# Convolution taps that read the PSUM bank and accumulate in place, with SiLU on two heads at once

**Trace summary.** How to read it: one execution, slowest core, us unless ns; L and a number is a source line. 1 busy time by engine, 2 the same in 40 slices (tenths; PEclk the granted TensorE clock), 3 DMA queues, 4 the chain that set the end, 5 groups by cost and what they waited for, 6 DMA issues and landing times.

```text
span 4138.7 us, 150629 instructions
## 1 busy us (share of the span) xinstructions
PE 3760.6 (91%) x58148; PEld 3082.0 (74%) x58148; DVE 2841.4 (69%) x7473; ACT 2661.3 (64%) x8737; POOL 1091.7 (26%) x971
## 2 busy tenths in 40 slices
PE   2899999999999999999999999999999999999985
PEld 2677777777777777777777777777777777777774
DVE  5567677666677766677766767766667766767743
ACT  2766676666676666677666677666677666667641
POOL 0123232223232223232222232222232132322222
PEclk9999999999999999999999999999999999999997
DMA  2000000000000000000000000000000000000000
GB/s 80 2 5 7 8 3 7 8 7 8 7 5 6 7 8 8 8 5 5 8 7 8 7 5 5 8 8 8 8 5 5 8 7 8 7 8 3 7 5 6
DMA packets 25174, 34.77 MB, mean 8 GB/s; under 512 B 4962, under 2 KB 23778, under 8 KB 24162
## 3 DMA queue, kind: packets, MB, share of 16 engines
q1 hardware_dynamic: 24418, 24.54, 1.8%
HBM read 16.15 MB, written 8.39 MB: 6 GB/s over the span
## 4 chain that ended last, share of the span: by engine, by line
PE 61%; DVE 19%; issue 8%; ACT 6%; DVEq 1%; POOL 0%; ACTq 0%; POOLq 0%
PE bank L597 9%; PE bank L772 8%; PE bank L750 6%; DVE acc L1065 5%; PE bank L626 5%; PE bank L793 4%; PE bank L650 4%; PE bank L678 3%; PE bank L722 3%; PE bank L668 2%; DVE vt L1187 2%; PE bank L734 2%; PE bank L620 2%; ACT MA L887 2%; PE bank L707 2%
## 5 line engine op out<-in xcount | busy, mean ns | idle before, releaser
L1065 DVE SCALAR_TENSOR_TENSOR acc<-raw,cw,acc 128x256 f32<-128x256 f32 x2304 | 1104.8, 531 | 55.8 <-ACT acc L810 31.5
L597 PE MATMUL bank<-xT,wq 128*128 128x262 f32 x3072 | 815.0, 397 | 3.4 <-ACT bank L835 2.1
L597 PEld LDWEIGHTS bank<-xT,wq 128*128 128x128 f32 x3072 | 546.7, 192 | 101.1 <-issue 9.9
L810 ACT ACTIVATE raw<-bank 128x262 f32<-128x262 f32 x768 | 298.8, 389 | 374.1 <-PE bank L597 346.7
L1025 POOL TENSOR_SCALAR_AFFINE_SELECT MA<-MA 128x512 f32<-128x512 f32 x128 | 80.3, 637 | 1206.5 <-DVE MA L1175 1206.3
L810 ACT ACTIVATE acc<-bank,cw 128x256 f32<-128x256 f32 x768 | 361.5, 471 | 0.0
L772 PE MATMUL bank<-wgu,xqT 128*128 128x352 f32 x1024 | 334.3, 470 | 0.4 <-issue 0.2
L1191 DVE TENSOR_TENSOR oo<-bank,oo 128x512 f32<-128x512 f32 x128 | 88.3, 690 | 316.7 <-PE bank L734 315.0
L414 POOL TENSOR_TENSOR qy<-qy,qm 128x704 f32<-128x704 f32 (+1 forms) x96 | 148.4, 1545 | 595.0 <-DVE qm L412 595.0
L650 PE MATMUL bank<-qk 128*128 128x128 f32 x2048 | 279.8, 286 | 17.8 <-DVE ks L1168 17.5
L678 PEld LDWEIGHTS bank<-W,XX 32*32 32x32 f32 x16384 | 169.2, 105 | 164.5 <-issue 155.8
(11 more groups left out here) (162 smaller groups left out, 8089.4 us busy)
## 6 DMA issues: line engine op xcount, KB each, us to landing
xin<-in_L_attn_x_dram SPq DMA_DIRECT2D x32, 256.0 KB, 2.7
out_dram<-x SPq DMA_DIRECT2D x32, 256.0 KB, 2.1
wq<-in_L_attn_W_qkvz_dram SPq DMA_DIRECT2D x2, 2048.0 KB
wo<-in_L_attn_W_out_dram SPq DMA_DIRECT2D x1, 1024.0 KB
qk<-in_L_ffn_w_down_dram SPq DMA_DIRECT2D x1, 704.0 KB
qk<-in_L_ffn_w_gate_dram SPq DMA_DIRECT2D x1, 640.0 KB
qk<-in_L_ffn_w_up_dram SPq DMA_DIRECT2D x1, 640.0 KB
cst<-in_constants_dram SPq DMA_DIRECT2D x1, 272.0 KB
```

The source lines that it names most:

```text
L597: last = pe.matmul(ps[:, 0:NB * (HALO + P)], wq[:, k, col:col + D], xT[:, par, k, :, :], start=(k == 0), stop=(k == CB - 1))
L810: return act.activation(dst, src, ACT.Copy, **kw)
L1065: dve.scalar_tensor_tensor(out=a, in0=raw[:, j % RAW, :, k:k + P], scalar=cw[:, j, k:k + 1], in1=a, op0=ALU.mult, op1=ALU.add).then_inc(co ...
```

**Timings so far.**

- time, median of 3 runs: 4137.39 us (4135.65 to 4142.62)
- profiled execution: its time: 4140.39 us
- profiled execution: its span: 4138.7 us
- PE (TensorE matmul) busy: 3760.6 us, 91%
- DVE (VectorE) busy: 2841.4 us, 69%
- ACT (ScalarE) busy: 2661.3 us, 64%
- POOL (GpSimd) busy: 1091.7 us, 26%
- chain that ended last: PE 61%, DVE 19%, issue 8%, ACT 6%
- SiLU of the convolution, 768 calls of 128x256: 184.9 + 92.1 = 277.0 us, 412 ns each

**Reference program.**

```python
qkvz = (x @ W_qkvz).reshape(Bx, Tx, HK, 2 * DK + 2 * ratio * DV)     # 8 heads, DK = DV = 128
q, k, v, z = jnp.split(qkvz, [DK, 2 * DK, 2 * DK + ratio * DV], axis=3)
mixed = jnp.concatenate([q.reshape(Bx, Tx, -1), k.reshape(Bx, Tx, -1), v.reshape(Bx, Tx, -1)], axis=-1)
xc = jnp.swapaxes(mixed, 1, 2)
conv = lax.conv_general_dilated(xc, conv_w, (1,), [(3, 0)], dimension_numbers=('NCH', 'OIH', 'NCH'),
                                feature_group_count=CONV_DIM)        # one filter of 4 taps per channel
conv = jnp.swapaxes(jax.nn.silu(conv), 1, 2)
qc, kc, vc = jnp.split(conv, [KEY_DIM, 2 * KEY_DIM], axis=-1)
# then: l2 norms of q and k, the chunked delta rule, a gated rms norm with silu(z), @ W_out,
# layer norm; fp4 quantised gate/up/down feed-forward, layer norm
```

**Patch.**

`raw` and `acc` go. ScalarE writes the scaled last tap straight from the bank to `qk` or `vv`, and no longer frees the bank; VectorE reads the other three taps from the bank, adds in place in `qk` or `vv`, and its last tap frees the bank. SiLU works in place on two heads with one instruction. `vv` gets a second half, as `qk` has. In the order of steps, taps 1 and 2 of a pair of heads now stand together in one group, the `sumsq` steps get groups of their own, and `FILLERS` is another string of the same 115 slots.

```diff
@@ groups_a
-        if m >= 1:
-            even.append(("tap", m - 1, 1))
-            odd.append(("tap", m - 1, 2))
+        if m >= 1 and not (m % 2 == 1 and 5 <= m <= H + 3):
+            even += [("tap", m - 1, 1), ("tap", m - 1, 2)]
         odd.append(("tap", m, 0))
...
+        out += [even, odd]
         if m % 2 == 0 and 4 <= m <= H + 2:
-            even.append(("sumsq", m // 2 - 2, 0))
-            odd.append(("sumsq", m // 2 - 2, 1))
-        out += [even, odd]
+            out[-1] += [("tap", m, 1), ("tap", m, 2)]
+            out += [[("sumsq", m // 2 - 2, 0)], [("sumsq", m // 2 - 2, 1)]]
...
-FILLERS = ("c,,c,a,,,,a,ac,ca,a,,cac,,,aa,,c,caa,,,c,a,ca,aac,cc,a,,,,ac,,,a,,a,,"
-           ",a,,ca,aa,,,cacacaaa,a,,ac,,,ac,,ca,cc,,,,a,,c,c,,a,,cc,,c,,aaa,,a,")
+FILLERS = ("ca,,c,,,,,,caaca,a,a,c,a,c,c,aa,,a,ca,,a,ca,aca,aacc,a,c,,a,ca,,c,,a,,,a,"
+           "a,,,,a,a,a,,a,aa,c,aacaaaca,acc,c,,a,cc,,,,a,c,,ca,a,,,,a,a,a,,,ca,cc,a,a")
...
-        raw = sb("raw", [P, RAW, NB, HALO + P])
-        acc = sb("acc", [P, RAW, NB, P])
...
-        vv = sb("vv", [P, H, NB, P])
+        vv = sb("vv", [P, 2, H, NB, P])
...
+        def mixed(par, j, n=1):
+            return qk[:, par, j:j + n, :, :] if j < 2 * H else vv[:, par, j - 2 * H:j - 2 * H + n, :, :]
@@ ScalarE
                 if kind == "act":
                     m = step[1]
-                    act.wait_ge(*tapped(t, 2 * m + 1, HALO - 1))
-                    for j in (2 * m, 2 * m + 1):
-                        dst = qk[:, par, j, :, :] if j < 2 * H else vv[:, j - 2 * H, :, :]
-                        act.activation(dst, acc[:, j % RAW, :, :], ACT.Silu).then_inc(silu_done.sem, 1)
-                    return
-                if kind == "conv":
-                    act.wait_ge(*tapped(t, step[1] - RAW, HALO - 1))
-                    act.wait_ge(*silu_done.at(t, 2 * (step[1] // 2 - 1)))
+                    for x in RA.to_wait([("conv", j) for j in (2 * m, 2 * m + 1)]):
+                        act.wait_ge(*RA.read(t, x))
+                    act.activation(mixed(par, 2 * m, 2), mixed(par, 2 * m, 2), ACT.Silu).then_inc(silu_done.sem, 1)
+                    return
...
-                    copy(raw[:, j % RAW, :, :], src)
-                    ins = copy(acc[:, j % RAW, :, :], src[:, :, HALO:], scale=cw[:, j, HALO:HALO + 1])
+                    copy(mixed(par, j)[:, 0], src[:, :, HALO:], scale=cw[:, j, HALO:HALO + 1]).then_inc(conv_scaled.sem, 1)
+                    return
@@ VectorE
                         if k == 0:
-                            dve.wait_ge(*RA.read(t, ("conv", j)))
+                            dve.wait_ge(*conv_scaled.at(t, j + 1))
                         else:
                             dve.wait_ge(*tapped(t, j, k - 1))
-                        a = acc[:, j % RAW, :, :]
-                        dve.scalar_tensor_tensor(out=a, in0=raw[:, j % RAW, :, k:k + P], scalar=cw[:, j, k:k + 1], in1=a,
-                                                 op0=ALU.mult, op1=ALU.add).then_inc(conv_done.sem, 1)
+                        ps, free = RA.to_read(("conv", j))
+                        src = ps[:, 0:NB * (HALO + P)].rearrange("p (b t) -> p b t", b=NB)
+                        a = mixed(par, j)[:, 0]
+                        dve.scalar_tensor_tensor(out=a, in0=src[:, :, k:k + P], scalar=cw[:, j, k:k + 1], in1=a,
+                                                 op0=ALU.mult, op1=ALU.add).then_inc(conv_tapped.sem if k < HALO - 1 else free, 1)
```

More of the change, by code:

```diff
@@ L39 @@
 TIE_DOWN = 1.0 + 2.0 ** -22
-RAW = 4
 GATE_STEPS = 19
@@ L139, in spine @@
     return out
-FILLERS = ("c,,c,a,,,,a,ac,ca,a,,cac,,,aa,,c,caa,,,c,a,ca,aac,cc,a,,,,ac,,,a,,a,,"
-           ",a,,ca,aa,,,cacacaaa,a,,ac,,,ac,,ca,cc,,,,a,,c,c,,a,,cc,,c,,aaa,,a,")
+FILLERS = ("ca,,c,,,,,,caaca,a,a,c,a,c,c,aa,,a,ca,,a,ca,aca,aacc,a,c,,a,ca,,c,,a,,,a,"
+           "a,,,,a,a,a,,a,aa,c,aacaaaca,acc,c,,a,cc,,,,a,c,,ca,a,,,,a,a,,,ca,cc,a,a")
 def schedule():
@@ L328, in post_ln_delta_ffn @@
         x_loaded = [tally(f"x_loaded{i}", 8) for i in range(2)]
-        conv_done = tally("conv_done", 3 * HALO * H)
-        silu_done = tally("silu_done", 3 * H)
+        conv_scaled = tally("conv_scaled", 3 * H)
+        conv_tapped = tally("conv_tapped", 3 * H * (HALO - 1))
+        silu_done = tally("silu_done", 3 * H // 2)
         ss_read = tally("ss_read", 2)
@@ L372, in turns @@
             body(NT, NT % 2, False, False, True)
-        taps = [x[2:] for x in SCHEDULE if x[:2] == ("A", "tap")]
+        taps = [x[2:] for x in SCHEDULE if x[:2] == ("A", "tap") and x[3] < HALO - 1]
         def tapped(t, j, k):
-            if j < 0:
-                j, t = j + 3 * H, t - 1
-            return conv_done.at(t, 2 * taps.index((j // 2, k)) + j % 2 + 1)
+            return conv_tapped.at(t, 2 * taps.index((j // 2, k)) + j % 2 + 1)
+        def mixed(par, j, n=1):
+            return qk[:, par, j:j + n, :, :] if j < 2 * H else vv[:, par, j - 2 * H:j - 2 * H + n, :, :]
         def bc(ap, shape, axis=2):
@@ L450, in post_ln_delta_ffn @@
         wtmp = flat[:, 0:WT + 2 * I]
-        wy, wm = flat[:, WT + 2 * I:WT + 2 * I + CH], vv[:, :, :, :].rearrange("p h b t -> p (h b t)")[:, 0:CH]
+        wy, wm = flat[:, WT + 2 * I:WT + 2 * I + CH], vv[:, :, :, :, :].rearrange("p a h b t -> p (a h b t)")[:, 0:CH]
         wscale = E[:, :, :].rearrange("p u t -> p (u t)")[:, 0:3 * CH // QB].rearrange("p (k n) -> p k n", k=3)
@@ L601, in stage_a @@
                     _, s, b = step
-                    pe.wait_ge(*silu_done.at(t, G * (s + 1)))
+                    pe.wait_ge(*silu_done.at(t, G * (s + 1) // 2))
                     for j in range(G):
@@ L646, in stage_b @@
                     if rest[0] == 0 and b == 0:
-                        pe.wait_ge(*silu_done.at(t, 3 * H))
+                        pe.wait_ge(*silu_done.at(t, 3 * H // 2))
                     other = H if kind == "kk" else 0
@@ L655, in stage_b @@
                     for h in heads:
-                        last = pe.transpose(ps[:, col(h)], vv[:, h, b, :], ident)
+                        last = pe.transpose(ps[:, col(h)], vv[:, par, h, b, :], ident)
                 elif kind == "P":
```

**Forecast.** TensorE was taken to bound the turn, with only its idle time to gain. Some 2 us less idle a turn, less 1 us for the ring, gave 32 us in all: 4105 us, range 4020 to 4215 us.

**Effect.** Change in run time: +4.5%.

The kernel after takes 4325.63 us (median of 4 runs, 4321.23 to 4331.17), the kernel before beside it 4140.01 us. The ratio is 1.0448, 95% interval [1.0427, 1.0469]: 186 us slower. The profiled execution took 4321.23 us, its span is 4319.2 us.

A forecast was written before the change was run, and what follows sets the result against it.

The forecast's parts named there:

- TensorE bounds the turn, and only its idle time, some 215 us, can be gained.: TensorE, mid-run: busy 118.3 of 125 us a turn; no matmul removed, so at most 6.7 us idle a turn can be gained.
- the sum: Whole turn: 2 us less idle, 1 us more from the ring; 1 us net gain, 32 us over 32 turns.
- ScalarE loses over 9 us of work a turn, and that helps only where the spine's copies queue behind it.: ScalarE: raw copy (298.8 us) gone, SiLU calls halved; over 9 us a turn off an engine TensorE seldom waits for.
- Taps from a bank cost no more, or get slightly shorter.: VectorE's 2304 taps: reading from a bank costs nothing extra, so they stay near 531 ns or get slightly shorter.
- About 1 us more a turn from the ring.: Three projection banks, now freed by VectorE after three taps: later projections wait for taps, 1 us more idle a turn.
- The rival that the prediction priced: VectorE lags, 12 head pairs each hold TensorE 0.5 us, 190 us in all: 4265 us; slower by over 0.2%: 0.36.
- Some 2 us less idle a turn from shorter queues and the new order.: TensorE's idle time: shorter queues on ScalarE and the new order of steps take some 2 us off each turn.

**Why the prediction was wrong.**

The main cause is the new order of steps. With the old path and the new order alone the kernel took 4372.6 us, 236 us over the kernel before. In the kernel after, three places of that order make up nearly the whole loss of 186 us. The largest is one letter of `FILLERS`: the last part of a quantisation on GpSimd stands just ahead of four mask products on VectorE that the spine waits for. Moving it behind them took 117 us away. Moving the transposes of x off the head of the turn, where they waited for their load, took 28 more, and moving `gsum` (the sums of the gates) one spine step away from the taps that free its bank took 37 more. The kernel then took 4143.9 us, 0.2% over the kernel before, which itself came out between 4133.5 and 4140.0 us in the three batches of runs. The third place costs only together with the new path: with banks freed by ScalarE, as before, `gsum` waited 1.1 us in the same place.

Point by point:

- *TensorE bounds the turn, and only its idle time, some 215 us, can be gained.* Right in kind. But it counted only what could be gained: the same matmuls grew by 84 us in busy time, 2.6 us a turn, as the granted clock fell from 0.983 to 0.961 over the span, and the sum had no term for that. With the one letter moved the clock was 0.976, TensorE's idle time 61 us less, and its busy time 51 us less. A gap was paid for nearly twice.
- *ScalarE loses over 9 us of work a turn, and that helps only where the spine's copies queue behind it.* Right in kind; it lost 233 us, 7.3 us a turn. In one and the same order (the quantisation and the transposes of x both moved), the new path took 4180.7 us and the old one 4277.3 us, and TensorE waited 99.3 us for two of the spine's copies on ScalarE with the old path and 1.6 us with the new. In the kernel before it waited 1.5 us for them, so little was to be gained there.
- *Taps from a bank cost no more, or get slightly shorter.* Right: 475 against 531 ns, 138 us less in all. The reason was missed. The medians are 476 and 481 ns; the mean of 531 ns held taps that GpSimd had blocked, up to 1904 ns, and no tap from a bank took more than 486 ns. In the same slot of the new order, six taps with both tensors in SBUF took 5.46 us beside the three operations of GpSimd's quantisation, and six that read a bank took 2.43 us. The Trainium skill, "SBUF — State Buffer", section "Who interferes with whom", says that a VectorE instruction contends with a GpSimd instruction that reads SBUF when both its inputs are in SBUF, and, outside VectorE's two-port modes, not when at most one is. The traces agree on both sides: taps with one input in a bank keep their pace, taps and mask products with two inputs in SBUF are held.
- *About 1 us more a turn from the ring.* Too small: fills of ring A that follow the taps (projections, `sumsq`, `gsum`) waited 94.1 us (20.5 + 26.4 + 47.2) against 8.5 us before (3.4 + 5.1), 2.7 us a turn more. Half of that was a single step, `gsum`. The rival that the prediction priced, 0.5 us before each pair's second projection and 190 us in all, wasn't what happened: projections waited 20.5 us. That its time, 4265 us, came nearer than the forecast was luck. That the risk was real is shown by the new path in nearly the old order: 4523.1 us, with 315 us of such waits.
- *Some 2 us less idle a turn from shorter queues and the new order.* This is the step that failed: it enters the new order as a gain alone. The gain itself came, and in about this size: the waits for W, `MA` and `vt` shrank by 76 us, 2.4 us a turn (with the old path in the new order the waits for W grew instead, to 138.8 us, so their part is the new path's). But the same order put the quantisation beside the mask products, and the transposes of x where their load had not landed, and the waits there grew by 88 us (58 before the spine's first level, 30 before the transposes), 2.8 us a turn that the sum had no term for. Instead of 1 us less a turn it was 2.4 less, and 2.7 (ring), 2.8 (places in the order) and 2.6 (clock) more: 5.7 us more, or 182 of the 186 us. A reader of the diff could have laid out both strings slot by slot and seen the quantisation directly ahead of `first`, the x transposes in the first slot of the turn, and `gsum` in one group with the taps that must free its bank.

What stays open: the remaining 10 us, and the 61 us that fills of the ring still wait after all three moves (13.1 + 20.1 + 27.5), weren't taken apart. Nor was a collision put into the kernel before. That it is GpSimd's work that holds the mask products rests on their overlap in time, 4.97 us against 1.75 us, on their return to 414 ns when nothing but that work was moved, and on the taps, held or not beside the same work by where they read.

**What to carry to other kernels.**

When a diff changes a path and the order around it, price the order by itself: write both orders out slot by slot, and look at each step that moved for what it now runs beside (GpSimd reading SBUF beside VectorE with two SBUF inputs), what it now follows too closely (a load, or the reader that frees its buffer), and whether the critical chain passes there. A path that holds a buffer longer is neither good nor bad until its next fill has been given distance; here one step of distance was worth 37 us. A few microseconds of idle time on TensorE in each turn can cost almost twice their length, through the clock: here 61 us of it came with 51 us of longer matmuls. Where a new order is counted as a gain, ask also what it costs: here it came with 76 us of waits fewer and 88 us of others more.

**What the runs showed of the hardware.**

- Four VectorE products with both inputs in SBUF, 1.75 us alone, took 4.97 us beside three GpSimd operations of 1.68, 1.73 and 1.45 us. GpSimd's were hardly slowed (1.69, 1.69 and 1.39 us with taps from a bank beside them). Six scalar-tensor-tensor operations of 128x256 took 5.46 us beside them with both tensors in SBUF, and 2.43 us with one in PSUM. Over the whole run that operation with one input in PSUM had a mean of 475 ns and a largest duration of 486 ns in 2304; with both in SBUF the mean was 531 ns and the largest 1904 ns.
- The granted clock of TensorE was 1.00 in mid-run of the kernel before, where one stretch of four microseconds with 1.27 us idle kept it at 1.00 in the next four as well. In the kernel after it was 0.82 and 0.75 in the eight microseconds that follow one with 2.31 of 4 us idle (a gap of 3.71 us), and 0.69 in the four behind one with 1.03 of 4 us idle, around a gap of 1.45 us before `gsum`:

```profile
1084.00:1088.00 4.00, 2.97 (x24) 2.30 (x23) 2.35 (x8) 2.89 (x6) 0.00 (x0) 1.00 0.00 0
1088.00:1092.00 4.00, 3.58 (x24) 3.14 (x25) 2.79 (x8) 1.57 (x3) 0.00 (x0) 0.69 0.01 2
```
